# Expert stage of a graph layer: two accumulating stores without a wait between them, row numbers copied by VectorE

## The diff under test

GpSimd issues a group's two stores without a wait between them; they report to two semaphores. VectorE copies the row numbers, those of fetch k+2 as soon as the rows of group k+1 have landed, and those of store k when both stores of group k-1 have landed. The additions wait for stores no longer, since the copy ahead of them does. The memset of `sidx` and the two stores of zeros go ahead of GpSimd's waits at the start of the stage.

```diff
@@ -271,7 +271,8 @@
         xbT_ps, xbT_ok = sem("xbT_ps"), sem("xbT_ok")
         hid_ps, hid_ok = sem("hid_ps"), sem("hid_ok")
         y_ps, y_ok = sem("y_ps"), sem("y_ok")
-        y_out = sem("y_out")
+        y_out = [sem("y_out0"), sem("y_out1")]
+        skip_ok = sem("skip_ok")
 
         block = ctx.enter_context(nc.Block())
 
@@ -420,51 +421,40 @@
             gathers(0, turns * 2 * RING, rest, turns * 2, 0)
 
 
-            pool.wait_ge(slots_ok, 1)
-            pool.wait_ge(xn_out, 16 * NT + 16)
-            pool.wait_ge(x1_out, 16 * NT + 16)
-
             def add_rows(h, rows):
                 g.indirect_dma_start(
-                    out=out, out_offset=bass.IndirectOffsetOnAxis(ap=sidx[:, h:h + 1], axis=0), in_=rows,
-                    in_offset=None, bounds_check=N - 1, oob_is_err=False, compute_op=ALU.add).then_inc(y_out, 16)
-
-            def slots(to, which, k, done, ready, after=None):
-
-                c = nc.values_load(group_col[0:1, bass.ds(k, 1)], engines=[pool.engine], min_val=0,
-                                   max_val=NSLOT - 2,
-                                   skip_runtime_bounds_check_because="it is held below the last column")
-                if after:
-                    pool.wait_ge(*after)
-                g.tensor_copy(to[:, :], slot_i[:, which, bass.ds(c, 2)]).then_inc(done, 1)
-                wait_apart(pool, done, ready, (slots_ok, 1))
-
-            def fetch(k, after=None):
-                slots(gidx, 0, k, g_idx_ok, k + 1, after)
+                    out=out, out_offset=bass.IndirectOffsetOnAxis(ap=sidx[:, h:h + 1], axis=0),
+                    in_=rows, in_offset=None, bounds_check=N - 1, oob_is_err=False,
+                    compute_op=ALU.add).then_inc(y_out[h], 16)
+
+            def fetch(k):
+                wait_apart(pool, g_idx_ok, k + 1, (slots_ok, 1))
                 for h in range(2):
                     g.indirect_dma_start(
                         out=xb[:, h * D:(h + 1) * D], out_offset=None, in_=xn_dram,
                         in_offset=bass.IndirectOffsetOnAxis(ap=gidx[:, h:h + 1], axis=0)).then_inc(xb_in[h], 16)
 
-            fetch(0)
-
-            g.memset(sidx[:, :], SKIP).then_inc(s_idx_ok, 1)
-            pool.wait_ge(s_idx_ok, 1)
+
+            g.memset(sidx[:, :], SKIP).then_inc(skip_ok, 1)
+            pool.wait_ge(skip_ok, 1)
             for h in range(2):
                 add_rows(h, zeros[:, :])
-                pool.wait_ge(y_out, 16 * h + 16)
-            fetch(1, (xbT_ps, 1))
+            pool.wait_ge(slots_ok, 1)
+            pool.wait_ge(xn_out, 16 * NT + 16)
+            pool.wait_ge(x1_out, 16 * NT + 16)
+            fetch(0)
+            pool.wait_ge(xbT_ps, 1)
+            fetch(1)
             with pool.Fori(0, last_group(pool, NE - 1)) as k:
-                fetch(k + 2, (xbT_ps, k + 2))
-                slots(sidx, 1, k, s_idx_ok, k + 2, (y_out, k * 32 + 32))
+                wait_apart(pool, xbT_ps, k + 2, (slots_ok, 1))
+                fetch(k + 2)
+                wait_apart(pool, s_idx_ok, k + 1, (slots_ok, 1))
                 for h in range(2):
                     wait_apart(pool, y_ok, k * 2 + (3 + h), (slots_ok, 1))
-                    if h:
-                        wait_apart(pool, y_out, k * 32 + 48, (slots_ok, 1))
                     add_rows(h, y_sb[:, h * D:(h + 1) * D])
             end = last_group(pool, NE - 1)
-            pool.wait_ge(y_out, end * 32 + 32)
             for h in range(2):
+                pool.wait_ge(y_out[h], end * 16 + 16)
                 pool.wait_ge(xb_in[h], end * 16 + 32)
 
         @block.tensor
@@ -1214,14 +1204,33 @@
             dve.wait_ge(slots_ok, 1)
             dve.wait_ge(b_in, 32)
 
+            def indices(to, which, k, done):
+                c = nc.values_load(group_col[0:1, bass.ds(k, 1)], engines=[dve.engine], min_val=0,
+                                   max_val=NSLOT - 2,
+                                   skip_runtime_bounds_check_because="it is held below the last column")
+                v.tensor_copy(to[:, :], slot_i[:, which, bass.ds(c, 2)]).then_inc(done, 1)
+
+            dve.sem_inc(y_ok, 2)
+            indices(gidx, 0, 0, g_idx_ok)
+            for h in range(2):
+                dve.wait_ge(xb_in[h], 16)
+            indices(gidx, 0, 1, g_idx_ok)
             start = 0
-            dve.sem_inc(y_ok, 2)
             for e in range(NE):
                 end = last_group(dve, e)
                 with dve.Fori(start, end) as k:
+
+
+                    for h in range(2):
+                        wait_apart(dve, xb_in[h], k * 16 + 32, (slots_ok, 1))
+                    indices(gidx, 0, k + 2, g_idx_ok)
+
+
+                    for h in range(2):
+                        wait_apart(dve, y_out[h], k * 16 + 16, (slots_ok, 1))
+                    indices(sidx, 1, k, s_idx_ok)
                     for h in range(2):
                         wait_apart(dve, y_ps, k * 2 + (3 + h), (slots_ok, 1))
-                        wait_apart(dve, y_out, k * 32 + (16 + 16 * h), (slots_ok, 1))
                         v.tensor_tensor(y_sb[:, h * D:(h + 1) * D], ps_y[h][:, 0:D],
                                         b2_bc[:, e * D:(e + 1) * D], ALU.add).then_inc(y_ok, 1)
                 start = end
```

## The program it belongs to

```python
def gnn(h, src, dst, rel_type, norm, bases, w_comp):
    weight = einsum('rb,bio->rio', w_comp, bases)
    xw = einsum('ni,rio->nro', h, weight)
    msg = xw[src, rel_type] * norm
    return relu(segment_sum(msg, dst, num_segments=h.shape[0]))

def ffn(x, Wg, bg, W1, b1, W2, b2):
    _, idx = top_k(x @ Wg + bg, 2)
    mask = one_hot(idx, 8).sum(axis=-2)
    h = gelu(einsum('td,edh->teh', x, W1) + b1[None])
    y = einsum('teh,ehd->ted', h, W2) + b2[None]
    return einsum('ted,te->td', y, mask)

x = x + gnn(layernorm(x), src, dst, edge_type_32, edge_weight1, bases, w_comp)
x = x + ffn(layernorm(x), Wg, bg, W1, b1, W2, b2)
```

## Where the time went without the edit

| | us |
|---|---|
| median of 3 runs | 2836.84 (2835.56 to 2839.29) |
| the profiled execution's own time | 2835.6 |
| span in its trace | 2833.2 |
| first fetch for the expert stage starts at | 2238.89 |
| busy over the span: TensorE, GpSimd | 2243.7, 1871.6 |
| up (L677), down (L687), of one group each | 3.62, 3.62 |
| the four transposes (L668) of one group | 0.63 |
| granted TensorE clock, 2500 to 2600 us | 0.91 of full speed |

### Profiler output for the unedited kernel

How to read it: one execution, slowest core, us unless ns; L and a number is a source line. 1 busy time by engine, 2 the same in 40 slices (tenths; PEclk the granted TensorE clock), 3 DMA queues, 4 the chain that set the end, 5 groups by cost and what they waited for, 6 DMA issues and landing times. The chain is left out here.

```text
span 2833.2 us, 52987 instructions
## 1 busy us (share of the span) xinstructions
PE 2243.7 (79%) x10341; PEld 1844.0 (65%) x10343; DVE 1090.6 (38%) x4069; ACT 673.9 (24%) x1717; POOL 1871.6 (66%) x2002
## 2 busy tenths in 40 slices
PE   4569888888888887887888888787888677777775
PEld 3347766766766776776676676676677566666664
DVE  6864444435434444444444443443444300000000
ACT  3632222222212222222222222221221222222221
POOL 1337777777777777777777777777777255545554
PEclk6889999999999999999999999999999898999998
DMA  6233333333333333333333333333333322222222
GB/s 190 83 131 115 112 112 113 113 113 112 114 111 112 114 113 112 112 113 113 113 112 113 112 113 113 111 115 110 112 115 112 104 49 45 46 47 44 49 48 41
DMA packets 147251, 285.51 MB, mean 101 GB/s; under 512 B 33642, under 2 KB 90012, under 8 KB 147100
## 3 DMA queue, kind: packets, MB, share of 16 engines
q0 software_dynamic: 97824, 238.37, 31.3%
q10 hardware_dynamic: 29492, 30.76, 3.2%
q1 hardware_dynamic: 19912, 16.12, 1.8%
HBM read 253.11 MB, written 33.09 MB: 101 GB/s over the span
## 5 line engine op out<-in xcount | busy, mean ns | idle before, releaser
L407 POOL DMA_INDIRECT ffn_w<-h_scratch,idx x1612 | 1552.3, 963 | 550.1 <-issue 389.7
L573 PE MATMUL psum<-ffn_w,S 128*128 x4704 | 1195.0, 407 | 328.1 <-SPq L349 193.7
L573 PEld LDWEIGHTS psum<-ffn_w,S 128*128 128x128 f32 x4704 | 918.4, 202 | 522.9 <-issue 398.6
L1063 DVE SCALAR_TENSOR_TENSOR S<-nodes,dstT,coef 128x128 f32 (+1 forms) x2352 | 662.6, 347 | 474.6 <-issue 344.1
L754 ACT ACTIVATE blk<-psum 128x256 f32<-128x256 f32 x392 | 150.2, 383 | 1267.2 <-PE psum L573 1267.2
L592 PE MATMUL psum<-bases_sb,aggT 128*128 128x256 f32 x1568 | 347.1, 379 | 0.1
L592 PEld LDWEIGHTS psum<-bases_sb,aggT 128*128 128x128 f32 x1568 | 298.6, 190 | 41.1 <-ACT aggT L763 0.2
L428 POOL DMA_INDIRECT out_rows<-coef,sidx x104 | 166.1, 1597 | 216.8 <-DMA out_rows<-coef,sidx 153.2
L1225 DVE TENSOR_TENSOR coef<-psum,coef 128x256 f32<-128x256 f32 x104 | 44.1, 425 | 535.9 <-DMA out_rows<-coef,sidx 338.5
L687 PE MATMUL psum<-ffn_w,coef 128*128 128x256 f32 x832 | 225.3, 433 | 0.0
L763 ACT ACTIVATE aggT<-psum 128x256 f32<-128x256 f32 x392 | 144.3, 368 | 304.6 <-PE psum L584 304.6
(11 more groups left out here) (170 smaller groups left out, 1091.6 us busy)
## 6 DMA issues: line engine op xcount, KB each, us to landing
ffn_w<-h_scratch,idx POOLq DMA_INDIRECT x1612
ffn_w<-in_L_ffn_W ACTq DMA_DIRECT2D x2, 4096.0 KB, 20.5
xt<-in_x ACTq DMA_DIRECT2D x48, 128.0 KB
out_rows<-x ACTq DMA_DIRECT2D x48, 128.0 KB
xn_scratch<-xn ACTq DMA_DIRECT2D x48, 128.0 KB
ffn_w<-in_x SPq DMA_DIRECT2D x6, 896.0 KB, 10.5
h_scratch<-ffn_w SPq DMA_DIRECT2D x6, 896.0 KB
bases_sb<-in_L_gnn_bases ACTq DMA_DIRECT2D x1, 2048.0 KB, 9.9
```

The source lines that it names most:

```text
L407: g.indirect_dma_start(out=ring[:, at:at + D], out_offset=None, in_=h_dram, in_offset=bass.IndirectOffsetOnAxis(ap=idx[:, half, 2 * k + t: ...
L573: mm = t.matmul(acc[jj % 2][:, 0:D], S[:, jj % 2 * STEP + u, :], ring[:, bass.ds((first + u) % (2 * RING) * D, D)], start=False, stop=Fals ...
L1063: op = v.scalar_tensor_tensor(S[:, jj % 2 * STEP + u, :].rearrange("p (b n) -> p b n", n=WIN), window, dstT[:, bass.ds(first + u, 1)], c.t ...
```

## On the chip

The edit saved 5.9% of the run time.

The changed kernel took 2670.16 us (median of 8 runs, 2668.52 to 2672.26) beside 2836.94 us for the kernel before (8 runs). The ratio is 0.9412, 95% interval 0.9401 to 0.9422: 166.8 us less. The profiled execution took 2675.06 us, with a span of 2673.3 us. A group is 256 rows; the stage has 52 of them.

What follows compares the result with a forecast made beforehand. The prediction took GpSimd to set the expert stage's pace at 10.88 us a group, falling to 8.5 us: 52 x (10.88 - 8.5) = 124 us, with about 3 us gained and lost elsewhere. It forecast 2713 us, 2680 to 2752 us.

Steps and rivals of the forecast that it cites:

- The step in the prediction that named this wait and GpSimd as what sets the pace: Expert stage: GpSimd sets 10.88 us a group, idle 3.08 us until the first store lands; waits sum to 153.2 us.
- the two copies of row numbers: GpSimd, expert stage: the change removes both copies, with most of about 1.9 us of gaps around them.
- 8.5 us a group: Expert stage after the change: 8.5 us taken for each of 52 groups instead of 10.88, saving 124 us.
- the right loop: Expert stage: store landing 4.7 us, VectorE near 1, addition 0.43, first store 1.6, second begun; 7.7 to 8.7 us.
- TensorE's floor: Expert stage: two products of 3.62 us plus 0.63 us of transposes, 7.9 us a group at the higher clock.
- The clock was expected to cost: TensorE, expert stage: somewhat more than 7.9 us where the clock drops; lower-clock matmuls take back about 3 us.
- The way to be slower: Expert stage: two accumulating stores delay each other, second landing over 7 us; 11.4 us a group, 2863 us; slower 0.02.
- some 3 us of gain, for the two stores of zeros: Start of the expert stage: the two stores of zeros leave it, worth perhaps 3 us more.

## Review

### Why the direction and the cause were right and the time 43 us too high

**The main cause of the gain.** GpSimd no longer waits for a landing between the two accumulating stores of a group. Before, it waited some 3 us there in each of 52 groups (153.2 us in all), in a chain in which only its own work and short gaps stood beside that wait. With that wait alone removed, and the row numbers still copied by GpSimd, the kernel took 2690.8 us instead of 2836.9: 146 of the 167 us. With only that wait put back into the changed kernel it took 2819.7 us. The step in the prediction that named this wait and GpSimd as what sets the pace was right. Issuing at once leaves a gap of 0.30 us, so 2.8 us of the 3.08 are won.

**The copies.** The prediction counted the two copies of row numbers among GpSimd's savings. Moving them to VectorE while the wait stays brings 17 us (2819.7 against 2836.9), and 20.6 us once the wait is gone (2690.8 to 2670.2; the earlier stores of zeros are in that difference too). By their records they and their gaps make up 2.86 us of GpSimd's chain (0.77 + 0.84 + 0.20 + 1.05). From start to start they are less, since the first copy begins while the store's record still runs and every issue has a gap of 0.30 us anyway: with the copies a turn of GpSimd is 8.12 us, without them an estimated 6.4 us (1.90 from second store to fetch, 1.32 to the next fetch, 1.27 to a first store that need not wait, as in the kernel with each half released by its own store, and 1.92 to the second store). Even these 1.7 us are not won in full. With the copies gone GpSimd reaches the wait for the additions earlier and waits 1.7 us there, because VectorE must first see the previous group's second store land. Only the difference to the next loop is won: 8.23 against 7.79 us a group.

**The step that failed: 8.5 us a group.** The prediction had the right loop (second store, its landing, copy, additions, first store, second store) and summed it to 7.7 to 8.7 us, then chose 8.5, near the top. The stage ran at 7.785 us a group, and 52 x 0.715 = 37 us of the 43 us of error lie there. Term by term: landing, wake-up, register load and start of the copy were taken as 4.7 + 1 us, and are 4.36 us in all. The 4.7 us was the distance of two stores' starts, in which GpSimd's own wake-up was already counted; the store itself lands 3.8 us after its issue. Copy and addition to the first store were taken as 0.43 us behind the register load, and are 1.53 us, for both additions are done before the store starts. The step from first to second store is 1.92 us, not 1.6, since 0.30 us of gap stand between two issues. The low end of the sum, 7.73 us, was close to 7.81, but by luck: the first term was 1.3 us too high, the other two 1.1 and 0.3 us too low. The allowance on top of it, up to 8.7 and then 8.5 us, had no row behind it.

**TensorE's floor was taken too high.** The prediction put TensorE next behind GpSimd, at 7.9 us a group. Adding the recorded durations, 3.62 + 3.62 + 0.63 = 7.9 us, put the floor above what the kernel then reached. Matmuls overlap at the borders of two groups of instructions: down starts at 2488.70 and up at 2492.15, 3.45 us later, though down's record is 3.62 us long. With VectorE's copy and additions cut into halves, each released by its own store, TensorE had no idle time left between 2400 and 2600 us and a group took 7.35 us; the kernel took 2645.5 us. That also shows that the changed kernel was 0.4 us a group above this floor, held by the landing of the second store.

**The clock was expected to cost, and did not.** The prediction gave TensorE "somewhat more" than 7.9 us where the clock drops, and 3 us in all for matmuls at the lower clock. Here is the stretch from 2400 to 2600 us, first before the change and then after it (length, busy time and count of TensorE's matmuls, its weight loads, VectorE, ScalarE and GpSimd, then the granted clock, the transfers' share and GB/s):

```profile
2400.00:2600.00 200.00, 152.85 (x649) 127.54 (x648) 15.71 (x37) 44.94 (x91) 102.38 (x111) 0.91 0.28 46
2400.00:2600.00 200.00, 191.85 (x921) 163.27 (x920) 33.43 (x104) 64.46 (x130) 132.37 (x102) 1.00 0.40 66
```

Before, in this stretch, the granted clock was 0.91 of full speed on average, TensorE was busy for 152.85 of 200 us, and down's matmuls, which came right after TensorE had waited for a fetch, took 442 ns each on average. After the change TensorE is busy for 191.85 of 200 us, the clock is 1.00, and they take 379 ns. The levels behind that average are 2.4 GHz and 1.2 GHz. With the wait put back into the changed kernel, the clock was 0.90 again and down's matmuls took 442 ns; with the wait alone removed, they were 1.00 and 379 ns. The Trainium skill's page "TensorE: Matmul & The Clock Gate", section "HAM oscillation — how this bites in real kernels", describes a TensorE that waits for transfers in every turn and starts each turn at the slow clock. The trace before agrees in part: down took longer than 3.62 us in 24 of 52 groups, mostly every second one. After waits of 3.38 and 3.47 us for the fetch it took 4.54 and 5.31 us (from 2503.38 and 2426.24 us), after a wait of 1.90 us 3.62 us (2513.74), but after one of 3.32 us also 3.62 us (2722.55). The clock was no cause of the gain by itself, since at the old pace TensorE stood waiting anyway, and GpSimd's stores waited only 1.0 us in all for an addition. But 16 matmuls at 63 ns more would be 1.0 us a group on TensorE, 7.35 + 1.0 = 8.35 us, more than the 7.79 reached. So the faster pace keeps up the clock that it needs; that last step is argued from the rows' averages, and no run held the clock low at the new pace.

**The way to be slower did not happen.** The prediction's rival was that two accumulating stores in flight, with fetches behind them, delay each other. The median from issue to landing stayed at 3.8 us for stores and 2.8 us for fetches in all five kernels that were measured, while the transfers' share rose from 0.28 to 0.44 of the engines' time. The Trainium skill, page "DMA: Bandwidth & Descriptors", section "Anatomy of one DMA — SWDGE (gpsimd) path", puts the fixed part of a transfer down mostly to the confirmation that the last byte has landed, not to the issue. No run here splits a landing into such parts. What the traces show is that a second store can be issued while the first is landing, and that the median landing of either does not grow by it.

**Start and end.** The prediction gave the start some 3 us of gain, for the two stores of zeros. In the trace the first transposes come 7.25 us later. About 3.0 us of that arose earlier, since the group table is ready at 2240.18 us instead of 2237.18, and such shifts come and go between executions: with the same code at the start, the kernel in which each half is released by its own store began its transposes at 2244.70. Another 4.2 us come from the first copy, which VectorE makes only once the bias loads have landed (2245.02, where GpSimd copied at 2237.90). By the second transposes, at 2257.43 against 2254.19, only the shift from earlier is left: the stores of zeros no longer stand in front of the second fetch, and from the first transposes to the second are 7.18 us instead of 11.19. At the end of the stage 4.8 us fell away that the prediction did not count: the last two stores start 1.93 us apart instead of 3.94, and the first of them 6.2 us after the last transposes instead of 8.9, since no wait for a landing stands between the stores of either of the last two groups.

### What to carry to other kernels

An engine that issues stores should not itself wait for a landing when the next store touches other rows and the landing only frees a buffer that another engine fills: give each store in flight its own semaphore and let the engine that refills the buffer wait. The Trainium skill has a reason for a semaphore each ("DMA: Bandwidth & Descriptors", section "Why a DMA increments its semaphore by 16 and not by 1"): with two transfers in flight on one semaphore a count can be reached before the earlier one has landed; no run here tried that.

To price such a change, sum every loop that is left, from start to start and not by durations, and take the longest sum as it stands. Here the loops were 7.35 us (TensorE), 7.81 (landing of the second store) and 8.12 (GpSimd with its copies), and each of three kernels ran close to the one that was its longest: 7.35 us a group with each half released by its own store, 7.79 in the changed kernel, 8.23 with the wait alone removed. Work taken off an engine is worth only the distance to the next loop, 20 us for copies that by their records looked like 2.86 us a group. And where a sum of records was close to the measured turn, check its terms one by one: here three wrong terms cancelled.

### What the runs showed of the hardware that was not expected

The median time from issue to landing of a 128-row indirect transfer did not depend on how many were in flight: 3.8 us for an accumulating store and 2.8 us for a fetch, with one store in flight or two. The longest landing of a store, between 2300 and 2600 us, was 3.9 us before and 4.2 us after.

Some copies of 128x2 row numbers take longer beside a store's issue. Here are the copies on GpSimd in the kernel before, over 2300 to 2600 us (minimum, median and maximum ns):

```profile
L439 POOL COPY gidx<-coef x28: 751/758/769, 2299.7 to 2595.7; 128x2 int32 x28
L439 POOL COPY sidx<-coef x28: 189/194/202, 2303.6 to 2599.6; 128x2 int32 x28
```

and on VectorE in the changed kernel:

```profile
L1211 DVE COPY gidx<-coef x39: 168/355/521, 2302.1 to 2599.0; 128x2 int32 x39
L1211 DVE COPY sidx<-coef x39: 168/169/332, 2299.9 to 2596.9; 128x2 int32 x39
```

The slow one is each time the `gidx` copy, which falls into the time of a store's issue (2488.77, within the store from 2488.04 to 2489.66). But it is not enough that the two overlap. With each half released by its own store nearly every `gidx` copy lies within a store's record too, and their median is 169 ns:

```profile
2485.36 1.58 POOL L425 DMA_INDIRECT out_rows<-coef,sidx  x1 [0.30 <-issue]
2485.53 0.17 DVE L1211 COPY gidx<-coef 128x2 int32 x1 [1.70 <-DMA coef<-xn_scratch,gidx]
```

What differs is the place: here the copy starts 0.17 us after the store, in the changed kernel 0.73 us after it. In the changed kernel's trace the copies that start 0.56 to 0.80 us after a store's start take 0.52 down to 0.28 us, and all of them end 1.07 to 1.08 us after it; those that start earlier than that take 0.17 us. So the delay belongs to one part of the issue, and not to the whole of it. The Trainium skill, page "SBUF — State Buffer", section "Who interferes with whom", says that copies of VectorE can hold the port that GpSimd needs, and the other way round. A delay that ends at a fixed moment fits it, but whether these copies run in the mode that the page names was not tried.

On GpSimd the slow copy is the one right behind its own store, and no other engine is in that; its cause stays open. From that copy to the fetch behind it are 1.61 us (2507.48 to 2509.09), and 1.01 us at the start of the stage, where the store ahead had been issued long before (2248.96 to 2249.97). The changed kernel's stores themselves took 1605 ns against 1597 before, so there nothing of it reached the path.
